# Query and key parts written to DRAM once and repeated by the loads; one row maximum moved inside a layer norm

**Profile.** One profiled execution on the slowest core, in us unless ns is written; L12 is line 12 of the kernel. 1 busy time (PEld: TensorE's weight loads), 2 busy tenths in 40 slices (PEclk: granted clock), 3 DMA queues, 4 the chain that ended last, 5 costly groups with the idle time before them and its releaser, 6 DMA issues.

```text
span 2621.3 us, 63954 instructions
## 1 busy us (share of the span) xinstructions
PE 2350.2 (90%) x23763; PEld 1625.5 (62%) x23763; DVE 1694.2 (65%) x4218; ACT 1397.1 (53%) x3001; POOL 845.0 (32%) x589
## 2 busy tenths in 40 slices
PE   3899988999898998989979899898988999889998
PEld 2456865568554776548745587455774567655685
DVE  2557764677637777377764776557764677656776
ACT  0466444764447554485543855447444574446644
POOL 3136121452205422064301642125321262213621
PEclk8999999999999999999999999999999999999999
DMA  8301132011310103101130012301132011320113
GB/s 261 119 1 21 19 102 83 4 20 17 111 74 4 26 11 110 74 9 21 29 130 37 13 20 64 123 5 19 19 104 83 1 20 19 103 83 1 23 17 106
DMA packets 226953, 137.98 MB, mean 53 GB/s; under 512 B 173567, under 2 KB 209799, under 8 KB 219431
## 3 DMA queue, kind: packets, MB, share of 16 engines
q1 hardware_dynamic: 208870, 125.48, 16.8%
q10 hardware_dynamic: 17780, 8.39, 1.1%
HBM read 95.10 MB, written 38.71 MB: 51 GB/s over the span
## 4 chain that ended last, share of the span: by engine, by line
PE 57%; ACT 17%; DVE 8%; issue 7%; DMA 6%; SPq 3%; POOL 1%; ACTq 1%; DVEq 0%; POOLq 0%
PE bank L947 9%; PE bank L717 4%; PE bank L522 4%; PE bank L708 3%; PE bank L639 3%; PE bank L1050 3%; ACT arena L1702 3%; ACT arena L1703 3%; PE bank L842 2%; DVE mx L1214 2%; ACT vq L1710 2%; PE bank L619 2%; PE bank L562 2%; PE bank L971 2%; PE bank L1071 2%
## 5 line engine op out<-in xcount | busy, mean ns | idle before, releaser
L1350 DVE SCALAR_TENSOR_TENSOR arena<-bank,conv,arena 128x510 f32<-128x510 f32 x320 | 237.1, 747 | 44.8 <-ACT arena L1703 26.8
L1998 POOL TENSOR_TENSOR arena<-upto,gk 128x1536 f32<-128x1536 f32 x32 | 88.1, 2753 | 452.9 <-DVE beta L1343 452.9
L1214 DVE TENSOR_REDUCE mx<-bank 128x2 f32<-128x768 f32 (+3 forms) x187 | 201.3, 1123 | 46.8 <-PE bank L563 45.6
L1990 POOL TENSOR_TENSOR arena<-arena 128x511 f32<-128x511 f32 x160 | 201.8, 1272 | 56.0 <-DVE arena L1350 56.0
L522 PE MATMUL bank<-mask_k,ident_bf 128*128 128x512 bf16 x824 | 211.2, 388 | 0.0
L1666 ACT ACTIVATE arena<-bank 128x384 f32<-128x384 f32 (+1 forms) x384 | 168.6, 547 | 46.9 <-PE bank L624 46.8
L779 PE MATMUL bank<-h_pad,arena 128*128 128x512 f32 x320 | 165.6, 615 | 28.5 <-DVE arena L1350 21.7
L562 PE MATMUL bank<-vq 128*128 128x512 bf16 (+3 forms) x544 | 121.2, 308 | 49.1 <-issue 21.4
L1687 ACT ACTIVATE arena<-bank,b1e 128x512 f32<-128x512 f32 x128 | 87.8, 686 | 116.8 <-PE bank L708 111.7
L1316 DVE SCALAR_TENSOR_TENSOR xs<-bank,comb,xs 128x128 f32<-128x128 f32 x256 | 72.1, 344 | 114.8 <-PE bank L717 114.2
L717 PEld LDWEIGHTS bank<-arena 128*128 128x128 f32 x1024 | 122.5, 192 | 23.1 <-issue 22.9
(11 more groups left out here) (307 smaller groups left out, 5784.7 us busy)
## 6 DMA issues: line engine op xcount, KB each, us to landing
vq<-q_rows SPq DMA_DIRECT2D x18, 1024.0 KB, 7.9
vq<-k_rows SPq DMA_DIRECT2D x18, 1024.0 KB, 10.9
arena<-w_bounce SPq DMA_DIRECT2D x16, 1024.0 KB, 6.0
q_rows<-qkp SPq DMA_DIRECT2D x81, 128.0 KB, 2.4
k_rows<-qkp SPq DMA_DIRECT2D x81, 128.0 KB, 2.4
arena<-wv_rows SPq DMA_DIRECT2D x8, 768.0 KB, 10.2
ogt<-wv_rows SPq DMA_DIRECT2D x8, 768.0 KB, 11.6
t_bounce<-blk_tx SPq DMA_DIRECT2D x32, 192.0 KB, 2.1
```

Source lines behind the costliest of these rows:

```text
L1214: V.reduce_max(dst, unit_scores(u), AX.X).then_inc(s_max, 1)
L1350: ins = V.scalar_tensor_tensor(a[:, k:T], ps[:, 0:T - k], conv[:, n, 3 - k:4 - k], a[:, k:T], ALU.mult, ALU.add)
L1990: G.tensor_tensor(acc[:, n % 4, 1:T], acc[:, n % 4, 1:T], second(n)[:, 0:T - 1], ALU.add).then_inc(taps_added, 1)
```

**Starting point.**

- time, median of 3 runs: 2632.04 us (2618.61 to 2632.81)
- time of the profiled execution: 2622.98 us, span 2621.3 us
- TensorE busy, granted clock (mean): 2350.2 us (90%), 0.984
- VectorE busy: 1694.2 us (65%)
- ScalarE busy: 1397.1 us (53%)
- GpSimd busy: 845.0 us (32%)
- queue of SyncE and other dynamic DMA (q1): 125.48 MB, 16.8% of 16 engines
- chain that ended last: PE 57%, ACT 17%, DVE 8%, issue 7%, DMA 6%, SP queue 3%
- writes of query and key parts: 81 + 81 of 128.0 KB, 2.4 us to landing
- loads of the stacks: 18 + 18 of 1024.0 KB, 7.9 and 10.9 us to landing

**Reference program.**

```python
h = _layernorm(x) * (1 + ca) + sa                 # layer 0
qkv = h @ w_qkv + b_qkv                           # q, k, v: 16 heads of 8
att = einsum('bhqd,bhkd->bhqk', q, k) / sqrt(8)
att = where(causal, att, -inf); att = softmax(att)
x = x + ga * ((att @ v) @ w_proj + b_proj)
x = x + gb * moe(_layernorm(x) * (1 + cb) + sb)
x = x + ga1 * gated_delta_net(_layernorm(x) * (1 + ca1) + sa1)     # layer 1
h = _layernorm(x) * (1 + cb1) + sb1               # the leaving norm
p = softmax(h @ router_w); w = top2(p) / sum(top2(p))
x = x + gb1 * (gelu(h @ w1 + b1) @ w2 + b2) * sum(w)
```

**Change tried.** Each part is written to DRAM once (`q_parts`, `k_parts`), and the loads of the stacks repeat it with a broadcast axis in their source. The spare rows of the stacks, which lay within the same load, get loads of their own. The order in SyncE's program is new: query parts, spare rows and query rows of the low half, key parts between them, spare and query rows of the high half, and then the key rows of both halves. The semaphore counts follow. On VectorE, the maximum of the first unit of scores goes from behind the modulation of the leaving norm to between the normalisation and the modulation.

```diff
+        part_rows = [dram(n, [PARTS, DA, HA, T], BF16) for n in ("q_parts", "k_parts")]
         stack_rows = [dram(n, [P, HA, T], BF16) for n in ("q_rows", "k_rows")]
...
                 if u == 0:
-                    pe.wait_ge(stacks_in[0], at(b, stacks_in[0], 32, ahead))
+                    pe.wait_ge(stacks_in[0], at(b, stacks_in[0], 96, ahead))
...
                     def layer_norm(k, src):
                         statistics(b, k, src)
                         normalise(b, k, src)
+                        if k == LEAVE:
+                            row_max(b, 1, 0)
                         modulate(b, k, h_t[:, :], mod_b[:, 2 * min(k, 3):2 * min(k, 3) + 2])
...
-                    row_max(b, 1, 0)
                     row_max(b, 1, 1)
...
             def enter_parts(b, ahead):
 
-                of_q = stack_rows[0][0:KS].rearrange("(n r d) h t -> n r h d t", n=PARTS, r=PARTS)
-                of_k = stack_rows[1][0:KS].rearrange("(r n d) h t -> n r h d t", n=PARTS, r=PARTS)
-                for i, rows in enumerate((of_q, of_k)):
-                    for n in range(PARTS):
-                        sp.wait_ge(qk_parts, at(b, qk_parts, PARTS * i + n + 1, ahead))
-                        for r in range(PARTS):
-                            sp.dma_start(rows[n, r], qkp[:, i, n, :]).then_inc(parts_out[i], 16)
+                q_parts, k_parts = part_rows
+
+                def write(i, n):
+                    sp.wait_ge(qk_parts, at(b, qk_parts, PARTS * i + n + 1, ahead))
+                    sp.dma_start(part_rows[i][n].rearrange("d h t -> h d t"), qkp[:, i, n, :]).then_inc(parts_out[i], 16)
+
+                def heads_of(half):
+                    return slice(HA // 2 * half, HA // 2 * (half + 1))
+
+                def load_spare(half):
+                    hs = heads_of(half)
+                    for stack, source in zip((q_stack, k_stack), stack_rows):
+                        sp.dma_start(stack[KS:P, hs, :], source[KS:P, hs, :]).then_inc(stacks_in[half], 16)
+
+                def load_queries(half, n):
+                    hs, rows = heads_of(half), PARTS * DA
+                    sp.dma_start(q_stack[rows * n:rows * (n + 1), hs, :],
+                                 q_parts[n, :, hs, :].unsqueeze(0).to_broadcast([PARTS, DA, HA // 2, T])).then_inc(stacks_in[half], 16)
+
+                def load_keys(half):
+                    hs = heads_of(half)
+                    every = k_parts.rearrange("n d h t -> (n d) h t")[:, hs, :]
+                    sp.dma_start(k_stack[0:KS, hs, :], every.unsqueeze(0).to_broadcast([PARTS, PARTS * DA, HA // 2, T])).then_inc(stacks_in[half], 16)
+
+                for n in range(PARTS):
+                    write(0, n)
                 if ahead:
                     sp.wait_ge(yd_ps, at(b, yd_ps, NG * 2))
                     sp.wait_ge(qs_ps, at(b, qs_ps, NG * NT))
-                for i in range(2):
-                    for stack, source, out in zip((q_stack, k_stack), stack_rows, parts_out):
-                        if i == 0:
-                            sp.wait_ge(out, at(b, out, IN_ROW[out.name], ahead))
-                        hs = slice(8 * i, 8 * i + 8)
-                        sp.dma_start(stack[:, hs, :], source[:, hs, :]).then_inc(stacks_in[i], 16)
+                load_spare(0)
+                write(1, 0)
+                sp.wait_ge(parts_out[0], at(b, parts_out[0], IN_ROW[parts_out[0].name], ahead))
+                for n in range(PARTS):
+                    load_queries(0, n)
+                write(1, 1)
+                load_spare(1)
+                write(1, 2)
+                for n in range(PARTS):
+                    load_queries(1, n)
+                sp.wait_ge(parts_out[1], at(b, parts_out[1], IN_ROW[parts_out[1].name], ahead))
+                load_keys(0)
+                load_keys(1)
```

More of the change, by code:

```diff
@@ L21 @@
     "ln_var": 4, "ln_rstd": 4, "ln_xn": 8, "ln_ps": 8, "h_ready": 8, "dve_step": 164, "act_step": 21, "pool_step": 0,
-    "qk_ps": 2, "qk_f": 2, "qk_parts": 6, "rest_made": 4, "v_ps": 1, "v_ready": 1, "parts_out_q": 144, "parts_out_k": 144, "stacks_in_low": 32, "stacks_in_high": 32, "s_ps": 22,
+    "qk_ps": 2, "qk_f": 2, "qk_parts": 6, "rest_made": 4, "v_ps": 1, "v_ready": 1, "parts_out_q": 48, "parts_out_k": 48, "stacks_in_low": 96, "stacks_in_high": 96, "s_ps": 22,
     "s_max": 22, "m_parts": 2, "m_ps": 2, "m_sb": 2, "m_out": 32, "m_in_0": 16, "m_in_1": 16, "st_ps": 48,
@@ L548, in scores @@
                 if u == 0:
-                    pe.wait_ge(stacks_in[0], at(b, stacks_in[0], 32, ahead))
+                    pe.wait_ge(stacks_in[0], at(b, stacks_in[0], 96, ahead))
                     pe.wait_ge(v_ready, at(b, v_ready, 1, ahead))
                 elif u == NU:
-                    pe.wait_ge(stacks_in[1], at(b, stacks_in[1], 32, ahead))
+                    pe.wait_ge(stacks_in[1], at(b, stacks_in[1], 96, ahead))
                     pe.wait_ge(s_max, at(b, s_max, NU - 1, ahead))
@@ L2148, in _ @@
             for i in range(2):
-                sp.wait_ge(stacks_in[i], at(NB, stacks_in[i], 32))
+                sp.wait_ge(stacks_in[i], at(NB, stacks_in[i], 96))
             sp.wait_ge(m_in[0], at(NB, m_in[0], 16))
```

**Outcome.** Slower: a run takes 6.5% more time than it did.

| | before | after |
|---|---|---|
| median | 2625.32 us (2618.06 to 2632.81, 4 runs) | 2799.55 us (2786.73 to 2802.98, 4 runs) |
| profiled span | 2621.3 us | 2801.0 us |
| mean granted TensorE clock | 0.984 | 0.949 |
| dynamic DMA queue q1 | 125.48 MB | 111.31 MB |
| written to HBM | 38.71 MB | 24.55 MB |

The ratio is 1.0654, with a 95% interval of 1.0601 to 1.0708: 174 us slower, with 14 MB less to move.

The account below looks back on a forecast made before the run. A serial chain at the crossing between batch rows was taken to bound the kernel, not an engine's throughput. Eight crossings at 1.4 us (11 us) plus 8 us in the prologue made 19 us off 2632: 2613 us, range 2598 to 2629.

Parts of the forecast that it names:

- The queue of SyncE stops being the limit: At batch-row crossings, 6 of 18 writes remain, which took 13.2 us to issue, so the sync queue no longer limits.
- The low half lands at about the same moment or one to two microseconds earlier: Low-half key stack at each crossing, its loads last in the queue: worth only some 0.2 us per crossing.
- the strongest way to the other side: At crossings, keys land 4 us later and the maximum holds VectorE: 3 us lost each, 2648 us; slower had chance 0.09.
- The moved maximum fills VectorE's hole of 1.57 us: Between normalising and modulating at each crossing, one maximum fits the idle; everything behind it comes 1.2 us sooner.
- Eight microseconds from the prologue: In the prologue, TensorE waits 12.96 us for the first stacks; twelve fewer writes save about 8 us, once.

Follow-up runs that it names:

- e1: The changed kernel with the broadcast axis of the key load inside and each query load taking 24 different rows, same writes and order: 2687.81 us, ratio 1.0247.
- e3: The kernel before with each stack load cut into 72 and 56 rows, the 72 read as one flat axis from their own DRAM tensor: 2673.36 us, ratio 1.0178.
- e4: The kernel before with stack loads cut into 72 and 56 rows, the 72 different rows read as 3 x 24: 2773.20 us, ratio 1.0558.
- e5: The kernel before with each 128-row stack load cut into two, partitions 0 to 63 and 64 to 127: 2665.01 us, ratio 1.0167.
- e6: The kernel before with each 128-row stack load cut into two, even and odd partitions: 2628.84 us, ratio 1.0018.
- e7: The changed kernel with the broadcast axis inside and the order of writes and loads of the kernel before: 2649.66 us, ratio 1.0087.

**Why the prediction was wrong.**

**The queue of SyncE stops being the limit: right, and worth little.** The changed kernel issues 6 writes instead of 18 and 14 MB less, as foreseen. What bounds the crossing is when the key stack has landed, and that got later: from the last key part being ready to TensorE's first scores it was 12.1 us before and is 29.2 us after.

**The low half lands at about the same moment or one to two microseconds earlier: this step failed.** It gave the new loads no term of their own: its sum holds nothing for a load of another shape being slower than the whole 128-row loads. The low half landed some 17 us later. TensorE waited 18 us per crossing for the key stack (144.3 us over eight crossings, 10.0 us before), and in the prologue its first scores came at 84.49 us instead of 62.75 us. Three things made that, and the runs take them away one by one:

1. **The main cause is the axis that repeats a part, which the change put outermost in the source of each query and key load.** Such a load ran on 3 of the 16 DMA engines: with these loads alone in the queue the profile shows a DMA share of 0.19, three packets under way at once for 97% of the time and 79 to 80 GB/s, where the whole 128-row loads of the kernel before moved 315 to 426 GB/s at a share of 0.90 to 1.03. A key load of 576 KB took 7.5 us, and 7.4 us of waiting behind the query loads of the high half, on the same engines, came ahead of it: 14.9 us from issue to TensorE's start. With the broadcast axis moved inside, and the same writes, order, bytes and repeated reading, the kernel took 2687.81 us instead of 2799.55 us: 112 of the 174 us. The reverse shows it as well: the kernel before, with 72 different rows read as 3 x 24, took 2773.20 us, and 2673.36 us with the same rows as one flat axis. As 3 x 24 the trace had the same share of 0.19, with three packets under way at once for 97% of the time from 1395 to 1405 us. With more rows outermost more engines took part: with 24 rows outermost in the key load (e1) it was 12 packets at once for 80% of the time from 1360 to 1362 us, at a share of 0.76, and with flat loads of 72 and 56 rows (e3) 12 to 14, at shares of 0.75 to 0.91.

2. **The order of the queue.** The last key write and all key loads stand behind the spare and query loads of both halves. The write took 12.9 us to land in the crossing looked at, and 11.4 us still with the axis inside. With the axis inside and the order of before, the median key write landed in 2.3 us and the kernel took 2649.66 us: another 38 us (36 us when each run is taken against the kernel before on its own chip). This is what the prediction named as the strongest way to the other side, keys landing late behind the other loads, at 2648 us; it saw this cause, at 3 us per crossing, and not the larger one.

3. **The loads no longer span all 128 partitions.** The kernel before, with each stack load cut into partitions 0 to 63 and 64 to 127, took 2665.01 us (ratio 1.0167, 1.0106 to 1.0227): the DMA engines about fully busy (share 0.95 to 1.10) at 205 to 242 GB/s. Cut into even and odd partitions it took 2628.84 us (1.0018, 0.9988 to 1.0048), at 328 to 426 GB/s. That is about 1.7 times the rate for the even and odd partitions (some 380 against 220 GB/s, means of the stretches read), with 16 packets or more under way at once for 81% of the time there and all the time with the halves; a packet of 8 KB took 309 ns (median) with even and odd partitions and 619 ns with the halves. The two runs differ in the partitions written and with them in the rows read; which of the two makes it, they do not show. The changed kernel cuts at partition 72 and, for queries, every 24. Its best arrangement tried, axis inside and order of before, stays 27 us above the kernel before, with the loads at 172 to 217 GB/s. These 27 us are what is left after the gains of the saved writes and the moved maximum. That the cut makes all of them is an inference: a variant of the changed kernel with loads over all partitions was not tried. Nor is it separated from a rival: in that arrangement the DMA share was 0.77 to 0.97, so some engines also stood idle, which the cut into two halves of 64 did not have.

The shares are those of the order in which the causes were taken away. They overlap: with the axis outermost, the query loads on 3 engines also held up the key write. Thirteen of its sixteen semaphore updates came within 6.4 us of its issue, the other three after 12.8 us. The order of before with the axis left outermost was not run.

**The moved maximum fills VectorE's hole of 1.57 us: right in kind, about twice too large.** With the maximum moved and nothing else changed, the kernel took 2621.51 us against 2624.62 us, a ratio of 0.9981 (0.9964 to 0.9998): some 3 to 5 us where 8 x 1.2 us had been forecast. The idle before the modulation went away, and a crossing, from the first scores to the end of the half's maxima, took 20.4 us instead of 21.4 us. In the changed kernel the maximum, ahead of the modulation, waits 18.20 us for the scores, but it did not hold the modulation back in the crossing looked at: VectorE idled another 1.33 us after it for TensorE's transposes.

**Eight microseconds from the prologue: the wrong way round.** The wait of 12.96 us became 34.77 us, by the same loads (share 0.19 at 78 to 80 GB/s from 66 to 84.4 us). With the axis inside and the order of before it was 7.21 us, and the first scores came at 57.84 us, 4.9 us earlier than in the kernel before: a gain of that kind is there, but the changed loads took more than it gave.

**A cost that was not counted.** While TensorE stood still its granted clock fell from 1.00 to 0.50 of full speed, and the first scores behind the wait took 0.61 us where they had taken 0.40 us. The mean clock of the execution went from 0.984 to 0.949. TensorE was busy for 2379.0 us instead of 2350.2 us with the same 23763 matmuls; these 29 us and the 156 us of longer waits for the stacks make up about all of the 180 us between the two profiled executions.

**What to carry to other kernels.**

Price a DMA by its shape and not by its bytes: look at the size of the outermost axis of its source, and at the partitions that it covers, before taking a rate from a row of another shape. A broadcast axis of 3 was costly outermost (2799.55 us), and far less so inside (2687.81 us); a load that repeats rows can repeat them inside, if the consumer allows another order of the rows. Here a DMA share stuck at 0.19, which is 3 of 16, at 79 GB/s pointed to the first fault, and a share of 0.95 to 1.10 at 205 to 242 GB/s, little more than half the rate of before, to the second.

**What was not expected of the hardware.**

- The loads with 3 as their outermost source axis ran on 3 of 16 DMA engines: share 0.19, three packets under way at once for 97% of the time, 79 GB/s, with rows that repeat (the changed kernel) and with rows that do not (e4).
- Two loads of 64 rows each, issued one behind the other, moved 205 to 242 GB/s where they took the lower and the upper 64 partitions (e5), and 328 to 426 GB/s where they took the even and the odd ones (e6). The DMA share was 0.95 to 1.10 in the first and 0.97 to 1.01 in the second, so the share alone did not show the loss.
- A 128 KB write of key parts landed in 2.3 us (median of e7) where no stack load of its crossing stood ahead of it in the queue, and took 12.9 us (the changed kernel) and 11.4 us (e1) where such loads did.
